# A graph network's mask tables: built in the max phases from a small spread table instead of stored in the first phase

## The diff under test

The mask of a cell is no longer stored. The low index now counts 1 to 256 within a cell of 256 nodes, so that one table of 49 x 128 per batch serves both halves of a cell. In the max phases a DMA spreads four cells of it for four batches over the partitions (`low_in`); ScalarE makes the mask of the lower half with two passes, and VectorE that of the upper half with one comparison. Masks are made three chunks ahead. A fourth PSUM bank holds products. Beside that, `splits` and its store move from the end of the round to unit 1 of a later one in the first max phase, the one-hots of row ends are made in two halves between the steps, the tables of the extra rows move up, some of them become bfloat16, and the carry over the extra rows is made in one round of TensorE and VectorE instead of one per batch.

```diff
-CJ = 5
-CHUNKS = -(-NBLK // CJ)
-ABUF = 5
+CQ = 4
+CHUNKS = -(-CELLS // CQ)
+ABUF = 3
+LBUF = 2
...
-    return 1 if cell == CELLS - 1 else cell % 3
+    return 2 if cell == CELLS - 1 else cell % 4
...
-            def store_masks(d):
...
-            def spread_low(d):
...
-            def load_chunk(J, c):
...
+            def load_low(g):
+
+                if g >= LBUF:
+                    sp.wait_ge(near_made, g - LBUF + 1)
+                    sp.wait_ge(far_made, g - LBUF + 1)
+                J, n, at = g // CHUNKS % BT, len(chunk_cells(g)) * P, chunk_cells(g)[0] * P
+                sp.dma_start(low_in[:, g % LBUF, :, 0:n],
+                             low_tab[J * ND:(J + 1) * ND, at:at + n].unsqueeze(0).to_broadcast([P, ND, n])).then_inc(low_loaded[g % LBUF], 16)
...
+            def near_mask(g):
+
+                n = len(chunk_cells(g)) * P
+                to = a_sb[:, g % ABUF, 0, :, 0:n]
+                act.wait_ge(low_loaded[g % LBUF], 16 * (g // LBUF + 1))
+                if g >= ABUF:
+                    act.wait_ge(cell_ready, cells_through(g - ABUF))
+                nc.scalar.activation(to, low_in[:, g % LBUF, :, 0:n], ACT.Abs, bias=minus_low[:, 0:1]).then_inc(distance_ready, 1)
+                act.wait_ge(distance_ready, g + 1)
+                nc.scalar.activation(to, to, ACT.Relu, bias=one_col[:, 0:1], scale=-1.0).then_inc(near_made, 1)
...
             def body_max(J, u):
                 later, n = not is_int(J, 0), J * U + turn * U + u
+                near_masks(J, u, 0)
                 if u:
                     copy_held(n - 1)
...
+                near_masks(J, u, 1)
...
                 if u:
                     copy_heads(n - 1)
+                near_masks(J, u, 2)
                 if u < U:
                     copy_row(n)
+                near_masks(J, u, 3)
...
-        def mask(d, h):
...
+        def far_mask(g):
+
+            n = len(chunk_cells(g)) * P
+            dve.wait_ge(low_loaded[g % LBUF], 16 * (g // LBUF + 1))
+            if g >= ABUF:
+                dve.wait_ge(cell_ready, cells_through(g - ABUF))
+            v.tensor_scalar(a_sb[:, g % ABUF, 1, :, 0:n], low_in[:, g % LBUF, :, 0:n], far_row[:, 0:1], None, ALU.is_equal
+                            ).then_inc(far_made, 1)
...
+                    g = (J + turn) * CHUNKS + cell // CQ + ABUF
+                    if cell == chunk_cells(g - ABUF)[-1] and g < 2 * BT * CHUNKS:
+                        far_mask(g)
...
-                for i in range(1, ND):
-                    dve.wait_ge(carry_made, F * (ND - 1) + (turn * (ND - 1) + i))
-                    v.tensor_tensor(rows_x[:, i, :], ps[i % 2][:, 0:D], rows_x[:, i, :], ALU.max).then_inc(rows_ready, 1)
+                dve.wait_ge(carry_made, F + (turn + 1))
+                v.tensor_tensor(flat(rows_x[:, 1:ND, :]), ps[0][:, 0:(ND - 1) * D], flat(rows_x[:, 1:ND, :]), ALU.max
+                                ).then_inc(rows_ready, ND - 1)
...
                 if u < U:
                     steps(J, u, n, 2)
+                    end_hots(J, u, b, 1)
+                    if u == 1 and ph == 1 and J > 1:
+                        splits(J - 2)
...
-                    if later and ph == 1:
-                        splits(J - 1)
```

More of the change, by code:

```diff
@@ L825 @@
 CELL_PARTS = [3, 3, 2, 2]
-assert CHUNKS % ABUF == 0 and CHUNKS == UNITS * (CHUNKS // UNITS) and NBLK % 2 == 0
+assert NBLK % 2 == 0
 def cells_of(u, part):
@@ L832, in cells_of, with chunk_cells, cells_through, unit_chunks @@
     return range(at, min(at + CELL_PARTS[part], CELLS))
+def chunk_cells(g):
+    return range(g % CHUNKS * CQ, min((g % CHUNKS + 1) * CQ, CELLS))
+def cells_through(g):
+    return g // CHUNKS * CELLS + chunk_cells(g)[-1] + 1
+def unit_chunks(u):
+    return range(u * CHUNKS // UNITS, (u + 1) * CHUNKS // UNITS)
+def unit_chunks_done(u, part):
+    return [p for p in range(CHUNKS) if chunk_cells(p)[-1] in cells_of(u, part)]
 def cell_bank(cell):
-    return 1 if cell == CELLS - 1 else cell % 3
+    return 2 if cell == CELLS - 1 else cell % 4
 def b_steps(b):
@@ L912, in build_by_batch @@
     row_f = sb("row_f", [P, 1])
-    low_row = sb("low_row", [P, 1])
+    far_row = sb("far_row", [P, 1])
+    minus_low = sb("minus_low", [P, 1])
+    one_col = sb("one_col", [P, 1])
     hot = sb("hot", [P, 2, BG, P])
@@ L1050, in build_by_batch @@
                                                         sem("b_low_copied"))
-    low_stored, low_loaded, a_made, a_stored = sem("b_low_stored"), sem("b_low_loaded"), sem("b_a_made"), sem("b_a_stored")
+    low_stored, low_loaded = sem("b_low_stored"), [sem(f"b_low_loaded{i}") for i in range(LBUF)]
+    distance_ready, near_made, far_made = sem("b_distance_ready"), sem("b_near_made"), sem("b_far_made")
     places_ready, comp_ready, comp_copied, xidx_ready, x_stored = (sem("b_places_ready"), sem("b_comp_ready"), sem("b_comp_copied"),
@@ L1061, in build_by_batch @@
     head_ready, head_copied = sem("b_head_ready"), sem("b_head_copied")
-    m3_loaded, a_loaded = [sem(f"b_m3_loaded{i}") for i in range(len(M3_PARTS) - 1)], [sem(f"b_a_loaded{i}") for i in range(ABUF)]
+    m3_loaded = [sem(f"b_m3_loaded{i}") for i in range(len(M3_PARTS) - 1)]
     cell_ready, cell_done, acc_ended, acc_turned = sem("b_cell_ready"), sem("b_cell_done"), sem("b_acc_ended"), sem("b_acc_turned")
@@ L1215, in body_sums @@
                         store_nodes(J - 1)
+                        store_parts(J - 1)
                 if k % 2 == 0:
@@ L1228, in body_sums @@
                     store_low(d)
-            def load_chunk(J, c):
[L1231 to L1234, removed]
+                if last and k in (1, 3, 5):
+                    if k == 1:
+                        sp.wait_ge(m3_stored, 16 * (BNC - 2) + 16)
+                    for i in ((0, 1), (2,), (3,))[k // 2]:
+                        load_parts(0, i)
+            def load_low(g):
[5 more added lines that the diff above has]
+                             low_tab[J * ND:(J + 1) * ND, at:at + n].unsqueeze(0).to_broadcast([P, ND, n])).then_inc(low_loaded[g % LBUF], 16)
             def load_parts(of, i):
@@ L1262, in body_max @@
                     if u == 1:
-                        sp.wait_ge(m3_stored, 16 * (node_base + BNC - 2) + 16)
+                        sp.wait_ge(m3_stored, 16 * (node_base + BNC - 3) + 16)
                     next_parts([1, 3, U].index(u))
[L1265 to L1268, removed]
+                for p in unit_chunks(u):
+                    g = (J + turn) * CHUNKS + p + ABUF + LBUF
+                    if g < 2 * BT * CHUNKS:
+                        load_low(g)
                 if u < U and more:
@@ L1279, in body_max @@
                     store_rows(J * K + (u - 1), rows_out[:, (u - 1) % 2, :])
+                if u == 2 and ph == 1 and not (is_int(J, 0) or is_int(J, 1)):
+                    store_parts(J - 2)
                 if u == 2 and later:
@@ L1320, in sync_program @@
                 sp.wait_ge(x_stored, 48 * NX)
-                sp.wait_ge(a_stored, 16 * NX)
+                sp.wait_ge(low_stored, 16 * NX)
+                load_low(0)
+                load_parts(0, len(M3_PARTS) - 2)
+                load_low(1)
                 load_places(0)
[L1323 to L1327, removed]
                 load_runs(0)
+                for g in range(LBUF, ABUF + LBUF):
+                    load_low(g)
             if ph:
-                turns(sp, body_max, tail, UNITS)
+                straight(body_max, tail, UNITS)
             else:
@@ L1476, in low_parts @@
                 for t in range(BG):
-                    mm = nc.tensor.matmul(ps_low[0:NBLK, 0:P], hot_hi[:, t, :], hot_n[:, t, :], start=t == 0, stop=t == BG - 1)
+                    mm = nc.tensor.matmul(ps_low[0:CELLS, 0:P], hot_hi[:, t, :], hot_n[:, t, :], start=t == 0, stop=t == BG - 1)
                 mm.then_inc(low_ready, 1)
@@ L1534, in dense @@
                         pe.wait_ge(cell_done, unit + (cell - 1))
-                    elif cell >= 3:
-                        pe.wait_ge(cell_done, unit + (cell - 2))
-                    elif cell == 1 and not (is_int(J, 0) and ph == 1):
+                    elif cell >= 4:
+                        pe.wait_ge(cell_done, unit + (cell - 3))
+                    elif cell == 2 and not (is_int(J, 0) and ph == 1):
                         pe.wait_ge(cell_done, unit)
[L1539 to L1542, removed]
+                    g, at = (J + turn) * CHUNKS + cell // CQ, cell % CQ * P
+                    if cell % CQ == 0:
+                        pe.wait_ge(near_made, g + 1)
+                        pe.wait_ge(far_made, g + 1)
+                    for h in range(2):
+                        j = 2 * cell + h
                         if j in M3_PARTS and is_int(J, 0):
@@ L1546, in dense @@
                             mm = nc.tensor.matmul(ps_cell[cell_bank(cell)][0:D, :].rearrange("p (s n) -> p s n", s=ND),
```

(85 more changed lines are left out.)

118 lines of the change are left out of this document (51 added, 67 removed).

## The program it belongs to

```python
# layer 0: edge-weighted sum
h = relu(edge_attr @ W1.T + b1); w = h @ W2.T + b2
agg = segment_sum(w * x[src], dst)
x = layernorm(x + relu(x @ Ws.T + bs + agg @ Wn.T + bn))
# layer 1: two max poolings, then residual and norm
def pool(x, Wp, bp, Ws, Wn, b):
    m = relu(x @ Wp + bp)
    agg = segment_max(m[src], dst)         # 0 where a node has no edge
    return x @ Ws + agg @ Wn + b
h = l2norm(relu(pool(x, ..1)))
h = l2norm(pool(h, ..2))
out = layernorm(x + h)
```

## The kernel as it stood

| what | value |
|---|---|
| median of 3 runs | 5134.01 us (5127.31 to 5135.74) |
| profiled execution | 5136.71 us, span 5134.9 us |
| TensorE busy | 4443.0 us (87%) |
| VectorE busy | 3599.5 us (70%) |
| GpSimd busy | 3489.0 us (68%) |
| ScalarE busy | 607.8 us (12%) |
| DMA | 1063.38 MB, mean 207 GB/s |

### One profiled run, no edit

The page is one execution under the profiler, slowest core; times in us unless marked ns, Lnnn a source line. Parts: engine busy times, 40 slices in busy tenths (PEclk is TensorE's granted clock), DMA queues, the critical chain, the costliest instruction groups (busy, mean ns, idle before and its releaser), DMA issues.

```text
span 5134.9 us, 80143 instructions
## 1 busy us (share of the span) xinstructions
PE 4443.0 (87%) x24436; PEld 3395.8 (66%) x24436; DVE 3599.5 (70%) x8328; ACT 607.8 (12%) x1592; POOL 3489.0 (68%) x3477
## 2 busy tenths in 40 slices
PE   6888888878888878579999999999799899899986
PEld 5777777767777767456666666666566666566654
DVE  6576666666666666457777777777577777777775
ACT  1111121111111111100001000100100000000000
POOL 7777777777777777467766666665277776666660
PEclk7555555655565555689999999999799999999997
DMA  5788787887887888876666666666576666666662
GB/s 161 213 249 246 231 255 229 250 252 217 259 240 234 259 226 239 246 246 194 189 194 194 178 185 196 192 177 191 175 198 187 186 193 192 184 176 198 185 182 84
DMA packets 725566, 1063.38 MB, mean 207 GB/s; under 512 B 322417, under 2 KB 620082, under 8 KB 710434
## 3 DMA queue, kind: packets, MB, share of 16 engines
q1 hardware_dynamic: 614338, 889.31, 53.5%
q0 software_dynamic: 110944, 170.63, 17.9%
HBM read 818.08 MB, written 241.51 MB: 206 GB/s over the span
## 4 chain that ended last, share of the span: by engine, by line
PE 43%; DVE 8%; issue 3%; DMA 1%; POOL 1%; ACT 1%; SPq 0%; DVEq 0%; ACTq 0%; POOLq 0%
PE b_ps L1546 30%; PE b_ps L1563 7%; PE b_ps L1608 2%; DVE b_acc L2169 1%; DVE b_x_run L2212 1%; PE b_ps L1427 1%; DVE b_ring L2179 1%; POOL b_ring L1372 1%; PE b_ps L1412 1%; PE b_ps L1553 1%; DMA b_a_sb<-b_a_tab 1%; PE b_ps L1617 1%; DVE b_x_keep L2237 0%; DVE b_node_new L2056 0%; DVE b_t L2099 0%
## 5 line engine op out<-in xcount | busy, mean ns | idle before, releaser
L1546 PE MATMUL b_ps<-b_a_sb,b_m_sb 128*96 128x512 bf16 x8232 | 1957.3, 393 | 117.6 <-DVE b_acc L2164 46.6
L1372 POOL DMA_INDIRECT b_ring<-b_m_tab,b_src_idx x1568 | 1527.7, 974 | 689.9 <-issue 545.8
L1352 POOL DMA_INDIRECT b_ring<-x_rows,b_src_idx x1563 | 1642.5, 1051 | 478.4 <-issue 476.1
L1546 PEld LDWEIGHTS b_ps<-b_a_sb,b_m_sb 128*96 128x96 bf16 x8232 | 1031.1, 128 | 861.0 <-issue 112.0
L2169 DVE TENSOR_TENSOR b_acc<-b_ps,b_acc 96x512 f32<-96x512 f32 x1316 | 901.8, 685 | 484.4 <-PE b_ps L1546 446.0
L1452 PE MATMUL b_ps<-b_w2a_sb,b_hT 97*128 97x96 f32 x3126 | 719.1, 401 | 318.9 <-DVE b_ring L2026 223.3
L1452 PEld LDWEIGHTS b_ps<-b_w2a_sb,b_hT 97*128 97x128 f32 x3126 | 649.6, 304 | 487.7 <-issue 224.4
L1463 PE MATMUL b_ps<-b_ring,b_hot 128*128 128x96 f32 x3126 | 687.6, 390 | 4.1 <-DVE b_ring L2026 4.0
L1463 PEld LDWEIGHTS b_ps<-b_ring,b_hot 128*128 128x128 f32 x3126 | 648.0, 302 | 4.5 <-DVE b_ring L2026 4.5
L1382 POOL DMA_INDIRECT b_x_ring<-b_m_tab,b_x_idx x336 | 317.6, 945 | 355.9 <-issue 255.7
L2179 DVE SCALAR_TENSOR_TENSOR b_ring<-b_ring,b_keep_b 128x96 f32<-128x96 f32 x1456 | 460.4, 316 | 48.8 <-DMA b_ring<-b_m_tab,b_src_idx 10.2
(11 more groups left out here) (177 smaller groups left out, 3518.5 us busy)
## 6 DMA issues: line engine op xcount, KB each, us to landing
b_a_sb<-b_a_tab SPq DMA_DIRECT2D x532, 640.0 KB
b_low_bc<-b_low_tab SPq DMA_DIRECT2D x56, 3136.0 KB
b_a_tab<-b_a_new SPq DMA_DIRECT2D x56, 3136.0 KB
b_ea_sb<-b_ea SPq DMA_DIRECT2D x112, 256.0 KB
b_ring<-b_m_tab,b_src_idx POOLq DMA_INDIRECT x1568
b_ring<-x_rows,b_src_idx POOLq DMA_INDIRECT x1563
b_x_rows_in<-b_xrel_tab SPq DMA_DIRECT2D x28, 577.5 KB, 5.1
b_agg<-b_agg_tab SPq DMA_DIRECT2D x42, 336.0 KB
```

The source lines that it names most:

```text
L1352: pool.indirect_dma_start(ring[:, s, t, :], None, x_rows, bass.IndirectOffsetOnAxis(src_idx[:, s, t:t + 1], 0)).then_inc(gathered0[s][t // ...
L1372: pool.indirect_dma_start(ring[:, u, t, :], None, m_tab[ph - 1], bass.IndirectOffsetOnAxis(src_idx[:, u, t:t + 1], 0)).then_inc(gathered1[ ...
L1546: mm = nc.tensor.matmul(ps_cell[cell_bank(cell)][0:D, :].rearrange("p (s n) -> p s n", s=ND), m3_sb[:, j, part3, :], a_sb[:, c % ABUF, :, ...
```

## Timing with the edit

The kernel now needs 0.82% more time.

The changed kernel takes 5173.34 us (median of 5 runs, 5162.4 to 5199.18), the kernel before 5135.74 us in the same comparison: ratio 1.0082, interval 1.0066 to 1.0098. It is slower by 0.8%, where 4948 us was forecast. The profiled execution took 5199.18 us, the longest of the five (5136.71 before).

The account below looks back on a forecast made before the run. The prediction took GpSimd's gathers to set the first phase's pace, and TensorE to be busy 94% and 92% in the max phases. Sum: 5134 - 130 (gathers) - 56 (max-phase rounds) = 4948 us, range 4850 to 5075.

Parts of the forecast that it names:

- A net gain of 2 us in each of 28 rounds: Max phases: work on TensorE's gaps, less the added mask work on VectorE and ScalarE, gains 56 us.
- The way to slower: Gathers keep 1.360 us; queued copies and far masks cost TensorE some 3 us per round: about 5215 us; slower 0.13.
- The moved splits: Max phases: four steps of 0.86 us, moved, act on TensorE's gaps; part of the 56 us gain.
- The carry over the extra rows in one round: Max phases: one round instead of three, each 0.48 us on TensorE alone; part of the 56 us gain.
- The fourth bank: Max phases: acts on TensorE's gaps, about 200 us of some 2,900 idle; no size of its own.
- 152 us at most, 130 likely: First phase: most of 0.097 us comes back on each of 1563 gathers once masks are no longer made there.
- VectorE's masks: Max phases: 364 far masks of about 0.61 us add 222 us to VectorE, idle a quarter of the time.
- ScalarE's passes: Max phases: two passes per chunk, at most 2.7 us each; ScalarE has room, though its small copies queue behind them.

## Afterwards

### Why the prediction was wrong

The main cause: in the first max phase ScalarE's copies of the node update (the turned node rows that TensorE multiplies next) stand behind masks in its one queue, and VectorE's splits (the cutting of node rows into bfloat16 parts) were put in front of the step that frees a product bank. TensorE stops at both places in a round, and its granted clock drops (0.50 and 0.83 in the 10 us around the two stops of one round, 1.00 between them). That phase grew from 1469.3 to 1607.0 us in the profiled executions, which ate the 68.6 us that the first phase gave and more. With the node copies ahead of the last two masks it took 1507.7 us, with the splits back at the round's end 1546.1 us, and with both 1431.0 us, with every mask still built in the max phases. The kernel with both took 5000.85 us, 2.4% less than before the change; in its trace 115.2 us of the gain are the first phase's and 36.0 us the max phases'.

- **"A net gain of 2 us in each of 28 rounds."** This is the step that failed: instead of gaining 56 us the max phases lost 131 us in the profiled executions. The prediction counted room: ScalarE "has room", and VectorE "is idle a quarter of the time". Room there was: ScalarE was busy half of the first max phase after the change. What counts is what stands in line when TensorE needs it. TensorE stood still 7.33 us for the node copy in the round that was looked at, and 98.4 us in all. With the node copies ahead of the masks and the splits back, the max phases were 36.0 us shorter than before the change, so the gain was there to be had, if not all of the 56 us.
- **The way to slower** was named, copies that queue behind masks, at 3 us in each of 28 rounds. That mechanism was right. The size of it was wrong: the node copy comes once a round and only in the first max phase, where putting it first gave 99.3 us in 14 rounds, 7.1 us a round. The other half of this way, that gathers keep their price, did not come true, so that its 5215 us came near the measured time in part by luck. The whole way had been given a chance of 0.13. Before the change TensorE lost just 15.9 us in all to that copy, since ScalarE made it as soon as its input was there; whatever is put ahead of it goes on the path.
- **The moved splits were counted as a gain.** They were a loss: four steps of 0.86 us stand in the middle of a round ahead of the step that frees a product bank, and TensorE waited 3.24 us for it in the round looked at, four banks or not. Putting them back at the round's end took 60.9 us off that phase. The carry over the extra rows in one round was rightly counted as a gain: TensorE's wait ahead of it fell from 48.0 to 1.6 us in all. The fourth bank was not tried by itself.
- **"152 us at most, 130 likely" from cheaper gathers.** The gather's price was right: 1.360 us with its issue before, 1.266 after, 1.263 forecast at best. The gain was not: the first phase fell by 68.6 us in the profiled execution, and by 19.9 to 115.2 us in the six traces with that code. TensorE, at 0.53 to 0.58 of its clock and busy 87 to 90% of the time, became the bound; GpSimd waits 49.6 us for it. With half of TensorE's edge weight products left out, the first phase took 2053.4 us, 161.5 us less than before the change.
- **VectorE's masks** were sized at 0.61 us each and took 0.716 us on the mean, 260.6 us in all for 222. It mattered little: with the comparisons cut from 512 to 16 columns of each batch the max phases gave 25.5 us back, and the kernel was not faster (5196.76 us).
- **ScalarE's passes** were sized at 2.7 us at most and took 1.90 us each on the mean. With the passes cut from 512 to 16 columns of each batch the two max phases were 118.8 and 48.4 us shorter, so the passes cost something in the second max phase too, where TensorE waits for no node copy. There TensorE's wait for the aggregated rows, whose load stands in the sync queue behind waits for masks, fell from 32.1 to 9.7 us; no run took that wait away alone, so its share is open.

The Trainium skill states in "Perfetto Trace Analysis", section "Tensor Engine Instruction", that ScalarE, VectorE and GpSimd are strict FIFO. The trace agrees: a copy whose input was there at 3008.1 us began at 3014.42 us, behind the rest of one mask and the whole of another.

What stays open: the first phase took 2099.7 to 2195.0 us in six traces of the same code, and the kernel with the node copies first and the splits back took the least, for which these edits give no reason. It also ran on another chip than the kernels with one of the two edits; the kernel before took 5133.56 us there and 5140.62 us on the other. Each phase length above is of one trace, and a max phase of the same code differed by some 15 us between traces: little beside the gains of 99.3, 60.9 and 176.0 us, but much beside the 25.5 us of the shorter comparisons.

### What to carry to other kernels

An engine that is busy a third of the time can still be the one that the critical engine waits for: before work is moved to an idle engine, list what that engine does for the critical one, where it stands in its queue, and how long the new work in front of it is. Work made ahead of need goes behind the copies that are needed now. When a bound is relieved, price the next one (here TensorE at 0.53 to 0.58 of its clock) before the whole gain is booked.

### What the runs showed of the hardware

- VectorE's mask comparisons slowed GpSimd's gathers here. Without masks in the first phase a gather took 963 for 1055 ns; with them in the max phases 1085 for 974 ns; and with 16 columns in place of 512 in each comparison there 989 ns, with the same transfers. In the max phases VectorE is the reason, then, not DMA traffic, which was lower than before the change; for the first phase, where both went, no run took them apart. The Trainium skill says in "GPSIMD Engine Reference", section "Key points", that GpSimd shares its SBUF interfaces with VectorE, and names contention with some kinds of VectorE instructions. The rows agree in that gathers slow while VectorE compares; no run shows the interface itself, or of which kind the comparisons are.
- TensorE's granted clock was 1.00 for the first 250 us of the changed kernel's trace and 0.53 to 0.58 from 500 to 2000 us, though TensorE was busy 0.87 to 0.90 of that time (0.87 from 500 to 1000 us, 0.90 from 1500 to 2000). In the trace with the node copies first and the splits back it held 1.00 until 400 us, was 0.68 on the mean of the first 2,000 us (0.62 in the changed kernel), and the first phase was the shortest of the six with all of its work (2099.7 us). The clock does not order the other five: there the mean was 0.60 to 0.62, for 2146.3 to 2195.0 us.
- A stop cost TensorE more than its length: the node product's first eight matmuls took 2.93 us behind the stop of 7.33 us (granted clock 0.50, 1.2 GHz), and 1.58 us in the round looked at with the node copies first (1.00, 2.4 GHz).
